# Order of work in the attention slots: query products, subtractions and the transfers of probabilities

### Which function is being tuned?

```python
# third layer (projected)
q = (x @ Wq.T).reshape(B, N, 12, 32); k = (x @ Wk.T)...; v = (x @ Wv.T + bv)...
a = einsum('bnhd,bmhd->bhnm', q, k) * SCALE + encoding_bias[:, None, :, :]
pad_mask = all(a == 0, axis=-1)
a = nan_to_num(softmax(where(pad_mask[..., None], -inf, a), axis=-1))
o = einsum('bhnm,bmhd->bnhd', a, v).reshape(B, N, 384)
return o @ Wo.T + bo
# fourth layer (not projected)
scores = einsum('bhqd,bhkd->bhqk', q, k) / sqrt(32) + beta * adj_e
scores = where(adj_e > 0, scores, -9e15)
out = einsum('bhqk,bhkd->bhqd', softmax(scores, axis=-1), v)
# each: x = layernorm(x + layer(x, adj))
```

### What does the change do?

Four edits, all in `heads_pass`. TensorE makes three query or key products ahead of the first scores of a slot and two ahead of the second, instead of two and two; ScalarE's copies follow that order, so the final apply comes behind three copies. In the last layer GpSimd does one chunk of low parts, then the subtractions 4 and 5, then the other chunks of low parts, then the additions (`outputs_in`), where it did low parts, additions, subtractions; there ScalarE takes exponentials 4 and 5 one values' copy earlier. Four of the 16 transfers of probabilities (w = 3) are issued by ScalarE in the last layer. VectorE transposes the probabilities ahead of maxima 2 and 3 in the last layer too.

```diff
@@ -1393,7 +1393,7 @@
             sync.wait_ge(exp_done, UNITS * (n + 1))
             sync.wait_ge(pt_done, T * n)
             for v in range(STRIPS):
-                for w in range(P // SQ):
+                for w in range(P // SQ if project(n) else 3):
                     sync.dma_start(pieces[SQ * v:SQ * v + SQ, w, :, :, :].rearrange("p m t a -> p m (t a)"),
                                    logits[n % 2][SQ * w:SQ * w + SQ, :, v, :, :].rearrange("p m t a -> p m (t a)"))\
                         .then_inc(pieces_loaded, 16)
@@ -1558,13 +1558,12 @@
             if n + 1 == groups:
                 pe.wait_ge(sh.w_ready, 19)
             if more:
-                query_key(n + 1, 0)
-                query_key(n + 1, 1)
+                for k in range(3):
+                    query_key(n + 1, k)
                 chunk_scores(n + 1, 0)
-                query_key(n + 1, 2)
                 query_key(n + 1, 3)
+                query_key(n + 1, 4)
                 chunk_scores(n + 1, 1)
-                query_key(n + 1, 4)
                 query_key(n + 1, 5)
         for t in range(T):
             output(slots - 1, t)
@@ -1601,6 +1600,15 @@
             row = logits[n % 2][:, k, :, :, :].rearrange("p v t a -> p (v t a)")
             nc.scalar.activation(row, row, ACT.Exp).then_inc(exp_done, 1)
 
+        def load_pieces(n):
+            act.wait_ge(exp_done, UNITS * (n + 1))
+            act.wait_ge(pt_done, T * n)
+            w = 3
+            for v in range(STRIPS):
+                nc.scalar.dma_start(pieces[SQ * v:SQ * v + SQ, w, :, :, :].rearrange("p m t a -> p m (t a)"),
+                                    logits[n % 2][SQ * w:SQ * w + SQ, :, v, :, :].rearrange("p m t a -> p m (t a)"))\
+                    .then_inc(pieces_loaded, 16)
+
         def values_out(n, t):
             act.wait_ge(v_done, T * n + t + 1)
             act.wait_ge(o_done, max(T * (n - 1) + t + 1, 0))
@@ -1648,36 +1656,40 @@
             if n:
                 exponential(n, 2)
                 exponential(n, 3)
-                if more and not alone:
-                    high_parts(n + 1)
+            if more and not alone:
+                high_parts(n + 1)
+            if n:
                 values_out(n, 0)
             if before:
                 outputs_high(n - 1, range(0, 2))
             if n:
+                if not before:
+                    exponential(n, 4)
                 values_out(n, 1)
-                exponential(n, 4)
+                exponential(n, 4 if before else 5)
             if before:
                 outputs_high(n - 1, range(2, 4))
             values_out(n, 2)
-            if n:
+            if before:
                 exponential(n, 5)
             values_out(n, 3)
+            if not project(n):
+                load_pieces(n)
             if more and alone:
                 high_parts(n + 1)
             if n == 0:
                 for k in range(2, UNITS):
                     exponential(0, k)
             if more:
-                query_key(n + 1, 0)
-                query_key(n + 1, 1)
+                for k in range(3):
+                    query_key(n + 1, k)
             if n:
                 final_apply(n - 1)
             if more:
-                query_key(n + 1, 2)
                 query_key(n + 1, 3)
+                query_key(n + 1, 4)
                 exponential(n + 1, 0)
                 exponential(n + 1, 1)
-                query_key(n + 1, 4)
                 query_key(n + 1, 5)
         final_apply(slots - 1)
 
@@ -1833,15 +1845,11 @@
             if more:
                 maxima(n + 1, 0)
                 maxima(n + 1, 1)
-            if project(n):
-                for t in range(T):
-                    probs_turned(n, t)
+            for t in range(T):
+                probs_turned(n, t)
             if more:
                 maxima(n + 1, 2)
                 maxima(n + 1, 3)
-            if not project(n):
-                for t in range(T):
-                    probs_turned(n, t)
         for t in range(T):
             divide(slots - 1, t)
         final_stats(slots - 1)
@@ -1858,8 +1866,8 @@
                                               .broadcast_to([P, 2, T, SQ]), ALU.subtract)
             ins.then_inc(sub_done, 1)
 
-        def low_parts(n):
-            for c in range(KC):
+        def low_parts(n, chunks=range(KC)):
+            for c in chunks:
                 pool.wait_ge(hi_done, KC * n + c + 1)
                 pool.wait_ge(lo_done, KC * n)
                 nc.gpsimd.tensor_tensor(hlo[n % 2][:, c, :], xt[n % 2][:, c, :], high(n)[:, c, :],
@@ -1895,15 +1903,19 @@
         take_off(0, 3)
         pool.wait_ge(vec_in, 16 * 3)
         for n in range(slots):
-            more, alone = n + 1 < slots, n <= groups
-            if n and more and not alone:
-                low_parts(n + 1)
-            if n:
+            before, more, alone = project(n - 1), n + 1 < slots, n <= groups
+            if more and not alone:
+                low_parts(n + 1, range(1))
+            if before:
                 outputs_in(n - 1)
             take_off(n, 4)
             take_off(n, 5)
             if n and more and alone:
                 low_parts(n + 1)
+            if more and not alone:
+                low_parts(n + 1, range(1, KC))
+            if n and not before:
+                outputs_in(n - 1)
             split_weights(sh, pool, "lo", *weights_of_slot(n))
             if n:
                 final_power(n - 1)
```

### Where does the old version spend its time?

One profiled execution on the slowest core, in us unless ns is written; L12 is line 12 of the kernel. 1 busy time (PEld: TensorE's weight loads), 2 busy tenths in 40 slices (PEclk: granted clock), 3 DMA queues, 4 the chain that ended last, 5 costly groups with the idle time before them and its releaser, 6 DMA issues.

```text
span 2735.8 us, 57977 instructions
## 1 busy us (share of the span) xinstructions
PE 2505.6 (92%) x22272; PEld 2167.7 (79%) x22272; DVE 1982.6 (72%) x4101; ACT 1288.8 (47%) x2641; POOL 1674.7 (61%) x1700
## 2 busy tenths in 40 slices
PE   8999999999998999999999978999999988888885
PEld 7999999999986888888888857788777776666664
DVE  5788888888886766676666568778887765565554
ACT  2344344444433444434443445555555555555554
POOL 6756755755767766666666656555555555555554
PEclk9999999999999999999999989999999999999998
DMA  5011111221142222222222154444444444445443
GB/s 158 31 49 60 58 53 53 70 65 41 56 119 88 69 59 65 64 70 53 65 70 59 39 143 115 111 100 110 110 117 120 120 107 125 119 123 127 120 109 93
DMA packets 377188, 238.28 MB, mean 87 GB/s; under 512 B 201168, under 2 KB 374864, under 8 KB 376912
## 3 DMA queue, kind: packets, MB, share of 16 engines
q1 hardware_dynamic: 376912, 234.58, 32.2%
HBM read 133.84 MB, written 50.33 MB: 67 GB/s over the span
## 4 chain that ended last, share of the span: by engine, by line
PE 67%; issue 11%; POOL 10%; DVE 8%; ACT 3%; DMA 0%; SPq 0%; POOLq 0%; DVEq 0%; ACTq 0%
PE bank L344 14%; PE bank L1462 12%; PE bank L888 11%; PE pair L888 11%; PE bank L326 3%; PE pair L326 3%; PE pair L1492 2%; ACT h_keys L1593 2%; PE bank L359 2%; POOL h_logitsa L1857 2%; PE bank L874 2%; DVE h_rec L1745 2%; POOL h_logitsb L1857 2%; PE bank L912 1%; PE pair L912 1%
## 5 line engine op out<-in xcount | busy, mean ns | idle before, releaser
L1462 PE MATMUL bank<-h_hhia,whi 128*128 128x512 f32 x450 | 189.0, 420 | 33.4 <-ACT h_val L1610 23.7
L1610 ACT ACTIVATE h_val<-bank 64x192 f32<-64x192 f32 x512 | 169.3, 331 | 86.5 <-PE bank L1470 80.2
L1185 POOL TENSOR_TENSOR l_hlo<-l_hf,l_hhi 128x576 fp32r<-128x576 f32 x96 | 134.8, 1430 | 115.1 <-ACT l_hhi L1005 115.1
L1593 ACT ACTIVATE h_keys<-bank,h_keycol,h_halves 128x512 f32<-128x512 f32 x192 | 139.0, 775 | 134.1 <-PE bank L1462 134.1
L1857 POOL TENSOR_TENSOR h_logitsb<-h_logitsb,h_mx 128x256 f32<-128x256 f32 x192 | 113.6, 616 | 140.9 <-DVE h_mx L1723 138.7
L1492 PE MATMUL pair<-h_keys,h_q 64*64 64x128 f32 x3072 | 107.0, 277 | 101.0 <-ACT h_keys L1593 98.2
L412 ACT ACTIVATE l_sides<-bank 128x512 f32<-128x512 f32 x192 | 113.1, 595 | 176.1 <-PE bank L344 176.1
L1857 POOL TENSOR_TENSOR h_logitsa<-h_logitsa,h_mx 128x256 f32<-128x256 f32 x192 | 114.6, 621 | 124.0 <-DVE h_mx L1723 121.8
L1492 PEld LDWEIGHTS pair<-h_keys,h_q 64*64 64x64 f32 x3072 | 83.7, 134 | 130.3 <-ACT h_keys L1593 124.4
L1462 PE MATMUL bank<-h_hhia,wlo 128*128 128x512 f32 x450 | 180.6, 401 | 0.0
L1082 DVE TENSOR_TENSOR l_val<-bank,l_vec 64x384 f32<-64x384 f32 x256 | 142.3, 556 | 40.2 <-PE bank L888 37.3
(11 more groups left out here) (267 smaller groups left out, 7937.8 us busy)
## 6 DMA issues: line engine op xcount, KB each, us to landing
h_strips<-x SPq DMA_DIRECT2D x128, 192.0 KB, 3.7
h_pieces<-h_logitsa SPq DMA_DIRECT2D x256, 96.0 KB, 2.2
h_pieces<-h_logitsb SPq DMA_DIRECT2D x256, 96.0 KB, 2.2
l_hf<-xt SPq DMA_DIRECT2D x16, 864.0 KB, 4.8
l_x<-x SPq DMA_DIRECT2D x32, 384.0 KB, 3.2
h_za<-x SPq DMA_DIRECT2D x16, 768.0 KB, 4.8
h_zb<-x SPq DMA_DIRECT2D x16, 768.0 KB, 5.1
l_x<-x SPq DMA_DIRECT2D x15, 768.0 KB, 4.6
```

Of the source, the lines that this page charges most:

```text
L1185: nc.gpsimd.tensor_tensor(hlo[:, c, :], hf[:, c, :], hhi[:, c, :], ALU.subtract).then_inc(lo_done, 1)
L1462: mm = nc.tensor.matmul(ring[k % 2][:, :], ww[:, c, m * P:(m + 1) * P], hh, start=(c == 0 and j == 0), stop=(c == KC - 1 and j == 2))
L1593: ins = nc.scalar.activation(keys[:, turn, :, h, :], ring[1][:, :].rearrange("p (g j) -> p g j", j=S), ACT.Identity, scale=halves[:, h:h + 1],
L1610: ins = nc.scalar.activation(val[S * p:S * p + S, 2 * t + b, :, p, 0:HD], src[S * b:S * b + S, :, p, :], ACT.Copy)
```

### How long did it take before?

| | |
|---|---|
| median of 3 | 2744.46 us (2743.5 to 2744.87) |
| profiled execution | 2737.55 us, span 2735.8 us |
| TensorE matmul busy | 2505.6 us (92%) |
| VectorE busy | 1982.6 us (72%) |
| GpSimd busy | 1674.7 us (61%) |
| ScalarE busy | 1288.8 us (47%) |
| TensorE busy, 1900 to 2100 us (third layer) | 182.92 of 200 us |
| TensorE busy, 2300 to 2500 us (fourth layer) | 161.19 of 200 us |
| granted clock in the same stretches | 1.00 and 0.96 of full speed |
| scores in the trace (line 1492) | 1585.9 to 2697.4 us |

### What was expected?

The prediction took TensorE to set the time in both attention layers. Savings of 42 us in the first and 65 us in the last made 107 us, less 5 us for collisions, giving 2642 us, range 2612 to 2685.

### Did it help?

The edit saved 4.1% of the run time.

| | median | lowest to highest |
|---|---|---|
| before | 2743.98 us | 2739.25 to 2744.87 |
| after | 2628.78 us | 2627.68 to 2633.99 |

The ratio is 0.9587, 95% interval 0.957 to 0.9604, so 4.1% less; the medians differ by 115 us. The profiled span fell by 109.9 us, from 2735.8 to 2625.9 us.

What follows compares the result with a forecast made beforehand.

Steps and rivals of the forecast that it cites:

- 5 us held back: Whole kernel: 5 us taken off the expected 107 us saving to allow for collisions.
- its two terms: Savings of 42 us in the first attention layer and 65 us in the last, together 107 us.
- Waits for keys in the third layer: First attention layer: scores' waits for ScalarE's key copies would hide under matmuls, saving some 42 of 48 us.
- busy enough to take a little back: First attention layer: VectorE's load would return a little of the 48 us of waits, leaving some 42 us saved.
- The fourth layer: 65 us expected: Last attention layer: slots fall from 33.9 to about 29.6 us, 4.3 us off in each of 15.
- 3.1 us for keys: Last layer, each slot: two scores' waits for key copies, about 1.55 us each, could go.
- 3.4 us for values: Last layer, each slot: first query product's 3.40 us wait behind values would end with subtractions ahead of additions.
- 1.7 us of slower clock: Last layer, each slot: 18 matmuls after the gap take 6.00 us against 4.32 us, 1.7 us to regain.
- the 4 us a slot given back: Last layer: not all 8.2 us would come; about 29.6 us a slot expected, against 25.7 us at best.
- the late final apply: Last layer: later additions delay statistics, shift and final apply, and ScalarE copies keys 3 only behind that apply.
- The strongest way to the other side: Late shift holds ScalarE's copies over 8 us per last-layer slot, VectorE stalls first-layer scores: 2750 us or more; slower 0.04.

Runs made afterwards that it cites:

- divisions in pairs: Kernel after with VectorE's third-layer divisions done for two tiles at a time, two small operations and two waits fewer a slot: 2596.83 us, ratio 0.9471.

### Why the prediction held, and where its terms did not

The forecast was 2642 us, 107 us off by its own sum less 5 us held back; the kernel took 2628.8 us, 115 us off. The direction was right and so was the total, but the total by luck: its two terms were both wrong, by 37 us too much and 39 us too little.

**Main cause of the outcome.** In the fourth layer the slot fell from 33.9 to 26.6 us, some 104 of the 110 us that the profiled span lost. Before, a loop held it: second scores, maxima, subtractions, exponentials, high and low parts, GpSimd's additions of 3.9 us, subtraction 5, exponential 5, the copy of values, and the next query products with two waits for keys. With the query order alone put into the kernel before, it took 2671.7 us; with the subtractions ahead of additions alone, 2688.8 us; with all of the change, 2628.8 us. TensorE is then busy 26.09 of 26.6 us. The whole needs the transposes of probabilities ahead of maxima 2 and 3 as well: with all of the change but these it took 2669.9 us, hardly less than with the query order alone.

**Waits for keys in the third layer: 42 us expected, about 5 us come.** The step that failed read TensorE's gaps as time to be had, with VectorE "busy enough to take a little back". It took nearly all back: a slot went from 36.6 to 36.4 us, and 2.4 us of idle TensorE appeared at the transposes of outputs, which wait for VectorE's divisions and GpSimd's additions. With six of VectorE's reductions left out (3.4 us of its busy time in a slot), the new order made a slot 33.6 us and the old 36.1 us; as the kernel stands, VectorE is busy 30 of 36.4 us and is fed by the first scores, which the new order does not start earlier (5.85 us behind the row statistics, 5.40 us before). The table ahead of the forecast gives VectorE 72%, an average over four layers; in a third-layer slot before it was 29.73 of 36.6 us, 81%, and this should have been followed through the slot from scores to divisions.

**The fourth layer: 65 us expected, 104 us come.** The gaps themselves were read rightly: 3.1 us for keys, 3.4 us for values and 1.7 us of slower clock, 8.2 us, of which 7.3 us came. What failed was the 4 us a slot given back, which made 29.6 us where 26.6 us were measured; the forecast named the late final apply for it. It does come later, and ScalarE copies keys 3 behind it, but in this row of the kernel after the apply waits 0.90 us, the copy ends as TensorE finishes the product ahead, and the scores start at once (over nine slots that wait was 0.9 us each):

```profile
2287.60 2.51 ACT L1632 ACTIVATE h_za<-h_za,h_small 128x384 f32<-128x384 f32 x4 [0.90 <-DVE h_small L1789]
...
2290.01 1.43 ACT L1592 ACTIVATE h_keys<-bank,h_keycol,h_halves 128x512 f32<-128x512 f32 x2
...
2291.49 1.10 PE L1492 MATMUL pair<-h_keys,h_q 64*64 64x128 f32 x32
```

The forecast put the apply, and all behind it, later than it is; which step of its chain was mis-timed it does not say, and that stays open. Nor did it price the early transposes: without them a slot took 29.2 us and only 4.7 us of the 8.2 us came.

**The clock.** The forecast tied 1.7 us a slot to the end of the 3.4 us gap. That is right: before, TensorE stood idle for 3.40 us up to 2304.15 us, and from 2305.0 to 2308.0 us the granted clock was 0.50 (1.2 GHz, the lower of its two levels), then 2.4 GHz again. But it is not the subtractions' alone: the query order by itself shortened that gap to 1.34 us, and the granted clock over a slot went from 0.95 to 1.00 (2.4 GHz throughout). The Trainium skill (TensorE: Matmul & The Clock Gate, section What's actually happening) has the array fall to half rate after idling and come back with activity. The trace agrees: 0.43 us from matmul to matmul for part of the first 18 after the gap before, 0.23 us later. So single effects of 72 and 55 us do not add up; part of the overlap is this clock, which either part restores (an estimate from 1.7 us a slot: some 26 us). With both parts and the transfers, but late transposes, some 70 us came, not 127 us.

**Parts that the forecast left without a price.** Transposes of probabilities ahead of maxima 2 and 3: put back behind, the kernel took 2669.9 us, 41 us more. Four transfers issued by ScalarE: with all on SyncE 2638.4 us, 9.6 us more; the forecast counted only their cost on ScalarE. Some 4 us of either figure lie ahead of the attention layers and are not explained. Together they pay only with the loop through the additions open: with additions ahead of subtractions, and the rest of the change in place, the kernel took 2703.4 us, 32 us more than with the query order alone.

**The strongest way to the other side** (the late shift holding ScalarE's copies for over 8 us a slot, VectorE stalling scores in the third layer, 2750 us or more) did not come: the apply waited 0.9 us, and VectorE held the third layer, at the transposes of outputs and not at scores, but no worse than before.

### What carries over to other kernels?

A wait on the busiest engine is worth its length only if the loop that sets the period runs through it. Follow the next result round the loop (here scores, maxima, divisions, transposes) and compare its length with the period before adding up gaps. Here a second engine was 81% busy, and the gap came back at the next place where the two meet. When an order change opens one loop, try the smaller ones on the new limit too: the same reductions left out on VectorE gave 6 us while TensorE waited for keys and 39 us once it did not. And undo parts one at a time before calling one useless: early transposes without early subtractions lost 32 us (with the four transfers), early subtractions without early transposes gained nothing over the query order alone, and the two together gained 43 us.

### What did the runs show of the hardware?

A small VectorE operation can last until the GpSimd operation that it meets has ended. In the timeline of the kernel after, the product of 128x12 with two inputs in SBUF took 0.95 us beside an addition on GpSimd, and ended at 1858.86 us, where GpSimd's ended at 1858.84 us. The tile before it, beside a shorter subtraction, took 0.55 us. Over the span, 64 of them had a median of 0.93 us. In the kernel before, where one came as GpSimd's subtractions were about to end (at 1894.91 us), it took 0.18 us. These are the rows, the last from the kernel before:

```profile
1856.60 0.55 DVE L1757 SCALAR_TENSOR_TENSOR h_rec<-h_amxa,h_rec 128x12 f32<-128x12 f32 x1
...
1857.82 1.02 POOL L1889 TENSOR_TENSOR h_o<-h_o,h_rowvec 128x384 f32<-128x384 f32 x1
1857.91 0.95 DVE L1757 SCALAR_TENSOR_TENSOR h_rec<-h_amxa,h_rec 128x12 f32<-128x12 f32 x1
```

```profile
1894.82 0.18 DVE L1745 SCALAR_TENSOR_TENSOR h_rec<-h_amxb,h_rec 128x12 f32<-128x12 f32 x1
```

With divisions in pairs (128x24) the same product took 0.49 us, before GpSimd's additions had begun, and 0.42 us, begun 0.64 us into the first of them and ended about when it did. Four products of 0.93 us against two of 0.46 us (both medians) are 2.8 us, which is why pairs saved 2.7 us of VectorE and not the 1.2 us forecast. The Trainium skill (SBUF — State Buffer, section SBUF: two separate sides) has the two engines share a pair of ports that one holds for a whole instruction. The trace agrees in the ends of these; no run changed GpSimd's work alone to prove it.
